# Inverse roots in PSUM columns, three split buffers for Wk, earlier first attends, and a last pair with its own operands and banks

**Trace summary.** The page is one execution under the profiler, slowest core; times in us unless marked ns, Lnnn a source line. Parts: engine busy times, 40 slices in busy tenths (PEclk is TensorE's granted clock), DMA queues, the critical chain, the costliest instruction groups (busy, mean ns, idle before and its releaser), DMA issues.

```text
span 543.3 us, 7797 instructions
## 1 busy us (share of the span) xinstructions
PE 517.0 (95%) x2798; PEld 447.8 (82%) x2798; DVE 372.6 (69%) x763; ACT 275.5 (51%) x510; POOL 256.2 (47%) x202
## 2 busy tenths in 40 slices
PE   9999989999999999998896899999999999999976
PEld 8888867888888888886695798999889899988955
DVE  5786744477998679879549465674767657576295
ACT  6664567667555274344465546354454535545130
POOL 2223245374690000409285734929478392955500
PEclk9999999999999999999899799999999999999988
DMA  7879730114387799942995070551808246120122
GB/s 217 263 242 356 263 119 17 40 39 138 103 301 236 307 319 335 354 161 77 350 357 183 2 232 20 202 187 59 309 21 294 94 167 224 48 88 21 59 77 77
DMA packets 48565, 94.49 MB, mean 174 GB/s; under 512 B 2944, under 2 KB 21504, under 8 KB 48400
## 3 DMA queue, kind: packets, MB, share of 16 engines
q1 hardware_dynamic: 46800, 88.49, 47.0%
q10 hardware_dynamic: 1728, 5.52, 3.0%
HBM read 75.12 MB, written 18.87 MB: 173 GB/s over the span
## 4 chain that ended last, share of the span: by engine, by line
PE 82%; DVE 7%; POOL 4%; ACT 3%; issue 2%; DMA 1%; DVEq 0%; SPq 0%; ACTq 0%
PE ps L1417 25%; PE ps L1493 17%; PE ps L1385 14%; PE ps L1512 12%; PE ps L1454 5%; PE ps L1474 4%; PE ps L1483 3%; POOL art L498 2%; DVE xs L944 1%; PE ps L1501 1%; POOL cn L498 1%; DVE rs L944 1%; DVE xs L1141 1%; POOL wk L498 1%; DMA wq_raw<-in_wq 1%
## 5 line engine op out<-in xcount | busy, mean ns | idle before, releaser
L1417 PE MATMUL ps<-ring,lhs 128*128 128x512 f32 x672 | 153.8, 390 | 0.0
L1417 PEld LDWEIGHTS ps<-ring,lhs 128*128 128x128 f32 x672 | 126.0, 188 | 26.6 <-issue 0.5
L1493 PE MATMUL ps<-art,xnt 128*128 128x288 f32 x768 | 108.6, 298 | 0.6 <-DVE xs L1141 0.5
L1493 PEld LDWEIGHTS ps<-art,xnt 128*128 128x128 f32 x768 | 103.5, 189 | 2.2 <-DVE xs L1141 1.8
L1385 PE MATMUL ps<-wq,wk 128*128 128x512 f32 x384 | 88.4, 390 | 4.0 <-POOL wk L498 3.6
L1385 PEld LDWEIGHTS ps<-wq,wk 128*128 128x128 f32 x384 | 71.7, 188 | 20.4 <-ACT wk L623 3.1
L1512 PE MATMUL ps<-bt,zs 128*128 128x512 f32 x336 | 84.8, 403 | 1.2 <-DVE xs L944 0.7
L1512 PEld LDWEIGHTS ps<-bt,zs 128*128 128x128 f32 x336 | 63.4, 193 | 14.4 <-DVE xs L944 1.1
L498 POOL TENSOR_TENSOR cn<-cn_raw,cn 128x512 fp32r<-128x512 f32 x32 | 42.0, 1334 | 44.0 <-ACT cn L623 44.0
L944 DVE TENSOR_TENSOR ring<-bq,ring 128x512 fp32r<-128x512 f32 x40 | 43.3, 1108 | 17.0 <-ACT ring L623 17.0
L498 POOL TENSOR_TENSOR lhs<-lraw,lhs 128x512 fp32r<-128x512 f32 x24 | 38.8, 1648 | 25.5 <-ACT lhs L623 13.3
(11 more groups left out here) (150 smaller groups left out, 769.8 us busy)
## 6 DMA issues: line engine op xcount, KB each, us to landing
bq<-in_ctx_t SPq DMA_DIRECT2D x8, 1024.0 KB, 8.0
g_scratch<-a SPq DMA_DIRECT2D x8, 1024.0 KB, 5.7
xt<-in_x_t SPq DMA_DIRECT2D x8, 1024.0 KB, 7.1
gb<-g_scratch SPq DMA_DIRECT2D x8, 1024.0 KB, 9.7
xs<-in_x SPq DMA_DIRECT2D x16, 512.0 KB, 4.3
cn_raw<-in_ctx SPq DMA_DIRECT2D x16, 512.0 KB, 8.4
out_x<-xs SPq DMA_DIRECT2D x32, 256.0 KB, 2.1
xbuf<-in_x ACTq DMA_DIRECT2D x10, 512.0 KB, 4.5
```

The source lines that it names most:

```text
L1417: last = nc.tensor.matmul(ps[:, s % 2 * 4 + b, :], lhs[m][:, a, k, b * P:(b + 1) * P], ring[:, k, c, :], start=(k == 0 and q == 0), stop=( ...
L1493: last = nc.tensor.matmul(ps[:, 2 * i + h, 0:ZC], xnt[i][:, a, k, :], art[:, c, k, h, :], start=(n < 2), stop=(n >= 46))
```

**Old kernel.**

| | before |
|---|---|
| time, median of 3 runs | 545.09 us (544.57 to 545.96) |
| time of the profiled execution | 545.35 us |
| its span | 543.3 us |
| TensorE busy, matmuls | 517.0 us, 95% |
| VectorE, ScalarE, GpSimd busy | 372.6, 275.5, 256.2 us |
| share of TensorE in the chain of waits | 82% |
| mean granted TensorE clock | 0.98 |
| read and written in HBM | 75.12 MB and 18.87 MB |

**Computes.**

```python
def attend(text, features, Wq, bq, Wk, bk):
    Q = einsum('btx,dx->btd', text, Wq) + bq
    K = einsum('bpx,dx->bpd', features, Wk) + bk
    attn = softmax(einsum('btd,bpd->btp', Q, K) / sqrt(1024))      # 128 x 128 in each sequence
    return einsum('btp,bpd->btd', attn, features)

def ffn(x, A_w, B_w, Wq_w, keys):            # 64 experts of rank 8, the best 16 are kept
    scores = einsum('bsr,er->bse', einsum('bsd,rd->bsr', x, Wq_w), keys)
    gate = softmax over the 16 largest scores, zero elsewhere
    z = einsum('bsd,nd->bsn', x, A_w)        # n: 512
    return einsum('bsn,on->bso', z * gate (8 columns each), B_w) * 2

x = x + tanh(g_xattn) * attend(layernorm(x), ctx, Wq, bq, Wk, bk)
x = x + tanh(g_ffn) * ffn(layernorm(x), A_w, B_w, Wq_w, keys)
```

**Modification.**

- `wk` has three split buffers instead of two and `wk_raw` four raw ones instead of two. In the last four blocks GpSimd splits the block of Wk ahead of the left operand.
- The inverse root (`rstd_of`) keeps two of its four columns in PSUM, so that each product of two columns has one in SBUF and one in PSUM; the number of operations stays nearly the same. The row maximum of the softmax goes to PSUM too.
- ScalarE splits `art` from slot 11 on, and GpSimd splits all of it ahead of the first `cn`. The first attends stand after chunk 0 of slot 13 instead of chunk 1. Four blocks of `bt` are loaded in slot 12, split by ScalarE ahead of the first squares, and by GpSimd ahead of the `cn` of pair 1, in halves.
- Pair 0: its transposes of z move from the end of the pair into pair 1, the scores of pair 2 move from pair 1 to the end of pair 0, and the second transposes of `xn` for pair 1 write banks 6 and 7 and don't wait for the gate.
- The last pair: both input products run one after the other; its z goes to operands of its own (`zs_end`), its seven output products to seven different banks, those of the pair before partly to other banks than before; the transposes of z stand between output products; ScalarE's exponentials of the gate come before its copies of output products; VectorE's additions are wider (one instruction for two or three half rows) and in another order.

```diff
-        wk = at("wk", 80, [P, 2, 2, H2], f32r)
-        wk_raw = at("wk_raw", 96, [P, 2, H2])
+        wk = at("wk", 80, [P, 3, 2, H2], f32r)
+        wk_raw = at("wk_raw", 96, [P, 4, H2])
...
-        C_OF_SLOT = {1: (0,), 2: (1,), 3: (2,), 4: (3,), 5: (4,), 6: (5,), 7: (6,), 8: (7, 8, 9), 9: (10, 11, 12),
-                     10: (13,), 11: (14,), 12: (15,)}
+        C_OF_SLOT = {1: (0,), 2: (1,), 3: (2,), 4: (3,), 5: (4,), 6: (5,), 7: (6,), 8: (7, 8, 9), 9: (10, 11, 12, 13),
+                     10: (14, 15)}
...
+        zs_end = at("zs_end", 128, [P, 7, 2, 2, P], f32r)
+        zs_end_raw = at("zs_end_raw", 128, [P, 7, 2, 2, P])
...
+        def norm_bank(p):
+
+            return {0: 0, 1: 7}.get(p, 4)
...
+        def zt_bank(p, i):
+            return {0: (2, 5), NPAIR - 1: (4, 2)}.get(p, (4, 5))[i]
+
+        def xt_bank(p, i):
+            return 6 if (p, i) == (1, 1) else 2 * i
+
+        def o_banks(m, p=0):
+            if p == NPAIR - 1:
+                return {P1: 3, P2: 4, P7: 5, P6: 2, P5: 0, P4: 1, P3: 6}[m]
+            if p == NPAIR - 2:
+                return {P1: 7, P7: 5, P2: 6, P6: 0, P5: 1, P4: 6, P3: 7}[m]
...
-                if n >= 2:
-                    sp.wait_ge(wk_lo, n - 1)
-                    sp.wait_ge(v_acc, n - 1)
+                if n >= 4:
+                    sp.wait_ge(wk_lo, n - 3)
+                    sp.wait_ge(v_acc, n - 3)
...
+                        load_bt(P1)
+                        load_bt(P7)
+                        sp.wait_ge(sl_done, Q4 * 12)
+                        load_bt(P2)
+                        load_bt(P6)
...
             for n in range(12, 16):
+                split_wk(n)
                 split_left(0, P1, n - 12, q11)
-                split_wk(n)
...
-                if k == 2:
-                    split_cn(0, 1)
-                if k == 5:
-                    split_cn(0, 0)
+            split_cn(0, 1)
+            split_cn(0, 0)
...
                 pool.wait_ge(bt_hi, m + 1)
-                tt(bt[m][:, 1, :, :], bt_raw[m][:], f(bt[m][:, 0, :, :]), ALU.subtract).then_inc(bt_lo, 1)
+                for k in range(2):
+                    tt(bt[m][:, 1, k, :], bt_raw[m][:, k, :], f(bt[m][:, 0, k, :]), ALU.subtract).then_inc(bt_lo, 1)
 
             split_bt(P1)
-            split_cn(1, 1)
-            split_cn(1, 0)
             split_bt(P7)
             split_bt(P2)
             split_bt(P6)
+            split_cn(1, 1)
+            split_cn(1, 0)
...
+                if s == 11:
+                    act.wait_ge(art_in, 32)
+                    act.wait_ge(c_done, 15)
+                    split_art(range(4))
                 if s == 12:
-                    act.wait_ge(art_in, 32)
-                    split_art(range(3))
                     split_cn(0, 1)
...
+            for m in (P1, P7, P2, P6):
+                split_bt(m)
             square(0, 0)
             square(0, 1)
             normalize(0, 0)
-            split_bt(P1)
...
+                if p == NPAIR - 1:
+                    exp_top(p, 0)
+                    exp_top(p, 1)
...
-            def rstd_of(rs, var, scale, w):
-
-
-                y, v, h, a = (rs[:, c, 0:w] for c in range(4))
-                nc.vector.tensor_scalar(h, var, -0.5 * scale, -0.5 * EPS, ALU.mult, ALU.add)
+            def rstd_of(out_, var, scale, at_, w):
+
+                y, v = (at_[:, c * w:(c + 1) * w] for c in range(2))
+                h, a = (rs_work[:, c, 0:w] for c in range(2))
                 own.done(nc.vector.tensor_scalar(v, var, scale, EPS, ALU.mult, ALU.add))
+                nc.vector.tensor_scalar(h, v, -0.5, None, ALU.mult)
                 own.done(nc.vector.tensor_scalar(a.bitcast(i32), v.bitcast(i32), 1, None, ALU.logical_shift_right))
                 own.done(nc.vector.tensor_scalar(y.bitcast(i32), a.bitcast(i32), -1.0, MAGIC, ALU.mult, ALU.add))
                 for step in range(3):
-                    own.done(tt(a, y, y, ALU.mult))
-                    own.done(tt(a, a, h, ALU.mult))
-                    own.done(nc.vector.scalar_tensor_tensor(y, a, 1.5, y, ALU.add, ALU.mult))
+                    own.done(tt(a, h, y, ALU.mult))
+                    own.done(tt(a, a, y, ALU.mult))
+                    own.done(nc.vector.scalar_tensor_tensor(out_ if step == 2 else y, a, 1.5, y, ALU.add, ALU.mult))
...
+                row_max = ps[:, score_bank(p), 3 * P:3 * P + 2]
+                own.done(nc.vector.tensor_reduce(row_max, logits[:], AX.X, ALU.max))
+                nc.vector.tensor_scalar(neg_max[:], row_max, -SCALE, None, ALU.mult).then_inc(max_done, 1)
...
-                rstd_of(rs2, x_var[:], 1.0 / D, 2)
-                tt(x_shift[:], x_mean[:], rs2[:, 0, :], ALU.mult).then_inc(ln_set, 1)
+                at_ = ps[:, norm_bank(p), 2 * P:2 * P + 8]
+                rstd_of(at_[:, 0:2], x_var[:], 1.0 / D, at_, 2)
+                nc.vector.tensor_copy(rs2[:], at_[:, 0:2])
+                tt(x_shift[:], x_mean[:], at_[:, 0:2], ALU.mult).then_inc(ln_set, 1)
...
+            def add_p1(q):
                 dve.wait_ge(op1_set, q + 1)
-                tt(x_of(q, 0, 0), x_of(q, 0, 0), o_p1[:], ALU.add).then_inc(v11_set, 1)
-                take_o11(q)
-                if then:
-                    top_scores(q + 1, 1)
-                    gate_z(q + 1, 1)
-                take_ou2(q)
+                row = x_of(q, 0).rearrange("p (h n) -> p h n", h=2)
+                tt(row, row, o_p1[:].unsqueeze(1).to_broadcast([P, 2, H2]), ALU.add).then_inc(v11_set, 1)
+
+            def add_p7(q):
+                dve.wait_ge(oe_set, q + 1)
+                own.done(tt(o_e[:], o_e[:], o_p1[:], ALU.add))
+                row = x_of(q, 1).rearrange("p (h n) -> p h n", h=2)
+                tt(row, row, o_e[:].unsqueeze(1).to_broadcast([P, 2, H2]), ALU.add).then_inc(v21_set, 1)
+
+            def add_p6(q):
+                dve.wait_ge(o_done, o_count(q, P6))
+                dve.wait_ge(v11_set, q + 1)
+                dve.wait_ge(v21_set, q + 1)
+                to = xs[q % 3][:].rearrange("p i (h n) -> p (i h) n", h=2)[:, 1:4, :]
+                tt(to, ps[:, o_banks(P6, q), :].unsqueeze(1).to_broadcast([P, 3, H2]), to, ALU.add)\
+                    .then_inc(ou2_set, 1)
...
+            p = NPAIR - 1
+            q = p - 1
+            split_xnt(p, 1)
+            take_o12(q - 1)
+            for i in range(2):
+                top_scores(p, i)
+                gate_z(p, i)
+            add_p1(q)
+            take_o11(q)
...
+            add_p4(q)
+            add_p3(q)
+            add_p1(p)
+            take_o11(p)
+            add_p7(p)
+            add_p6(p)
+            add_p5(p)
+            add_p4(p)
+            add_p3(p)
...
-                    if s == 13 and k == 1:
+                    if s == 13 and k == 0:
+                        pe.wait_ge(c21_set, Q4 * NPR - 2)
+                        attend(0, 0)
                         pe.wait_ge(c21_set, Q4 * NPR)
-                        attend(0, 0)
...
+            for p in range(NPAIR - 1):
+                q = p - 1
+                if p == 0:
+                    pe.wait_ge(ar_lo, KD)
+                    pe.wait_ge(r_lo, 1)
+                pe.wait_ge(xnt_lo, 4 * p + 2)
+                experts_in(p, 0, range(0, 8))
+                if p == 1:
+                    transpose_z(0, 0)
+                    transpose_z(0, 1)
+                if p >= 2:
                     scores(p + 1)
+                experts_in(p, 0, range(8, 40))
+                transpose_probs(p + 1)
+                experts_in(p, 0, range(40, 48))
+                pe.wait_ge(xnt_lo, 4 * p + 4)
+                if p >= 1:
+                    pe.wait_ge(zr_set, 2 * q + 2)
+                attend(p + 1, 0)
+                if p == 0:
+                    pe.wait_ge(c12_set, Q4 * NPR)
+                if p >= 2:
+                    pe.wait_ge(o21_set, q)
+                attend(p + 1, 1)
                 if p >= 1:
                     if p >= 2:
                         pe.wait_ge(o12_set, q)
                     out_product(q, P1)
+                pe.wait_ge(x1_set, 2 * (p + 1) + 1)
+                experts_in(p, 1)
+                if p == 0:
+                    pe.wait_ge(pt_lo, 2)
+                    scores(2)
                 if p >= 1:
+                    pe.wait_ge(x1_set, 2 * (p + 1) + 2)
                     out_product(q, P7)
                     out_product(q, P2)
                     pe.wait_ge(op1_set, q + 1)
                     out_product(q, P6)
+                pe.wait_ge(zg_set, 2 * p + 1)
+                transpose_xn(p + 1, 0)
                 if p >= 1:
                     pe.wait_ge(oe_set, q + 1)
                     out_product(q, P5)
                     pe.wait_ge(o11_set, q + 1)
                     out_product(q, P4)
+                if p > 0:
                     pe.wait_ge(zg_set, 2 * p + 2)
+                transpose_xn(p + 1, 1)
                 if p >= 1:
                     pe.wait_ge(ou2_set, q + 1)
```

(98 more changed lines are left out.)

202 lines of the change are left out of this document (44 added, 158 removed).

**Effect.** Run time went down by 3.5%.

| | before | after |
|---|---|---|
| time, median (lowest to highest) | 545.02 us (544.57 to 545.96) | 525.79 us (525.25 to 526.57) |
| ratio to before, 95% interval | 1 | 0.9646 (0.9627 to 0.9666) |
| time of the profiled execution | 545.35 us | 526.23 us |
| its span | 543.3 us | 524.4 us |
| TensorE busy, matmuls | 517.0 us | 510.5 us |

The account below looks back on a forecast made before the run. TensorE was taken to bound the kernel, with its idling and the clock lost around gaps to win. Terms 3 (Wk) + 4.5 (first attends) + 6 (pairs 0 and 1) + 3 (end) = 16.5 us, to 528.6 us, range 523 to 536.

Parts of the forecast that it names:

- What bounds the kernel: Whole kernel: TensorE, busy 517.0 of 543.3 us; the gain is its idling taken out plus clock lost around gaps.
- Wk, 3 us predicted: TensorE's four waits for GpSimd's halves of Wk, 3.6 us in all; more buffers let the split run ahead: 3 us.
- First attends, 4.5 us predicted: First attends: 3.1 us wait for cn's split and slow running (4.55 against 2.97 us) should both go: 4.5 us.
- Pairs 0 and 1, 6 us predicted: Pair 0 to 1: 7.4 us wait for zg; PSUM root, pair 2's scores, ungated bank gain 7, less 1 for moved work.
- The end, 3 us predicted: Last pair: TensorE runs through without its 2.4 us wait, but VectorE's additions then set the end: 3 us, not 6.
- strongest way to slower: ScalarE's B splits delay the first norm, GpSimd splits the second pair's ctx later; 6 us each, other gains half: 547 us.

**Why the prediction was right.**

The main cause of the 19.2 us is that TensorE, which bounds the kernel, stands 13.9 us instead of 26.3 us and works at a higher granted clock (0.994 instead of 0.98 on average), so that the same matmuls take 6.5 us less. The largest part of it, 8.8 us, lies between pairs 0 and 1, and there the new order of TensorE's work did most: with only that order put back the kernel took 532.75 us instead of 525.79, and 6.2 of the 8.8 us came back in that stretch. The earlier splits rest on the inverse root in PSUM, and so does a part of what the order brings: with the root put back into SBUF alone the kernel took 540.47 us, 14.7 us more. By itself, in the kernel before, the root in PSUM was worth nothing (ratio 0.9991, 0.9973 to 1.001).

Point by point:

- **What bounds the kernel.** The prediction took TensorE's gaps and the clock behind them as all there was to win. It held: of the 18.9 us between the spans of the two traces (543.3 and 524.4 us) 12.4 are gaps, and the 6.5 us of busy time are what the clock explains (517.0 us x 0.98 and 510.5 us x 0.994 are both 507 us).
- **Wk, 3 us predicted.** The third split buffer, the two more raw ones and the new order of the last splits take the 3.6 us of waiting away, and the second stage starts 4.7 us earlier. With these put back together the kernel took 530.90 us, 5.1 us more, and was 3.6 us later at the start of the second stage. The mechanism was right, the term too small: it took off from the 3.6 us of waits, where nothing stood in the way of the whole. The rest of the 4.7 us, 1.1, no run isolates.
- **First attends, 4.5 us predicted.** Measured 4.7 us in that stretch. GpSimd's split of A ahead of the context's block took the 3.1 us of waiting away; with the splits of A put back the wait came back as 4.8 us and the kernel took 531.98 us. The chunk less is the small part: with it put back the kernel took 527.16 us, too little to be clear by the times alone, and the next stretch began 1.1 us later in the trace. Not foreseen was a new wait of 1.3 us in slot 11 for the probabilities, as ScalarE there stands for the transfer of A ahead of its other work (A lands at 224.3 us); with the splits of A put back that wait was 0.2 us.
- **Pairs 0 and 1, 6 us predicted, 8.8 measured.** The prediction named the root in PSUM, the scores of pair 2 as a filling of the gap, and the transposes that need no gate, and expected the root in PSUM to take away what two small products had been held up, 4.60 us together. This last is the step that failed. The products did fall to 0.35 us beside a running GpSimd, but in the kernel before that alone brought nothing: the next steps of VectorE with their data in SBUF, those of the gate, were held up in their place (2.00 and 2.30 us), and TensorE waits for the gate. They are held up in the new kernel too (0.93 and 1.23 us, beside splits of half the length), and it was the order that made this harmless: the scores of pair 2 (3.73 us) fill the gap, and the second transposes go to a bank that needs no gate. With the old order TensorE waited 3.3 us for a gate that was ready 0.2 us later than in the new kernel, and its next transposes took 1.97 us instead of 1.04. Of the 8.8 us in this stretch, 6.2 came back with the old order alone, 4.7 with the root in SBUF alone, and 7.6 with both, so the two overlap. The other 1.2 us neither brings; they may come from GpSimd's splits of B in halves, and earlier, and no run puts those back, so that this stays open.
- **What the root in PSUM is for.** The prediction gave it a price only between pairs 0 and 1. Its worth lies mostly elsewhere: the change moves GpSimd's splits of A onto the root of slot 11 and those of B onto the root of pair 0. With the root in SBUF, TensorE waited 7.95 us for the probabilities in slot 11 instead of 1.29 us; of the 14.7 us, 8.4 were lost by the first attends, 1.7 in the norm of pair 0 and 4.7 in that of pair 1. With the splits of A back in slot 12 the root in SBUF still cost 8.7 us (540.64 against 531.98 us). There slot 11 loses nothing, but the norm of pair 0 loses more, as one step of the root stands 4.16 us beside the splits of B.
- **The end, 3 us predicted, 1.2 won.** That VectorE's additions would set the end was right (TensorE is done at 518.1 us, VectorE at 521.6 us), and the last 42 products fell from 12.20 to 9.96 us. Missed was that the last pair now waits for both splits of `xn` before its first input product; that is 2.1 us of standing, and in half of the executions profiled a lower clock behind it. With the second wait put after the first half of these products the kernel took 522.73 us, 3.1 us less. The term was too large by a cost that stood in the diff.

The total came out near the forecast since two terms were too small (by 1.7 and 2.8 us) and one too large (by 1.8 us). That the sum was only 2.7 us off is in part luck.

The prediction's strongest way to slower was that ScalarE's four blocks of B ahead of the first squares hold up the first norm, and that the second pair's context is split too late. Neither came: from the first attends to the first transposes of `xn` it takes 11.0 us in the new kernel and 11.4 in the one before, and the second pair's context is split by 267.5 us, 5.4 us ahead of its use. The price it gave, 547 us, isn't what its terms give either: with two costs of 6 us and half of the 16.5 us of gains it is 545.1 + 12 - 8.25 = 548.8 us.

The Trainium skill, page "SBUF — State Buffer", section "Who interferes with whom", says that a VectorE instruction with two SBUF inputs contends with a GpSimd instruction that reads SBUF, that one in a 2-port mode contends with GpSimd too, that whoever issues first has the ports for the whole instruction while the other "fully blocks", and that an instruction with at most one SBUF input outside those modes doesn't contend. By that rule the root with one column of each product in PSUM is free of GpSimd, and the traces agree: beside GpSimd's splits, two products on 2 columns take 0.35 us with one column in PSUM and 2.44 us with both in SBUF.

**What to carry to other kernels.**

When a small chain of VectorE steps is held up by GpSimd, look at the steps behind it before pricing its repair: here, freeing one link moved the hold to the next that works in SBUF, and what counts is the whole chain up to what the bound engine waits for. What helped here was to give the bound engine something to do in the meantime. And a part that measures nothing alone can still be what makes others possible: undo it in the finished kernel, beside adding it to the old one, before calling it idle.

**What the runs showed of the hardware.**

- Small VectorE steps (1 to 64 columns, 0.16 to 0.26 us alone) mostly took 0.9 to 1.3 us beside a run of GpSimd splits of 1.3 us each, and up to 2.3 us beside splits of 2.3 us: about what was left of a GpSimd instruction. This held for products of two SBUF columns and for most `tensor_scalar` steps with input and output in SBUF (one of 0.16 us was not held up); with input or output in PSUM the same steps of the root took 0.15 to 0.18 us.
- VectorE doesn't always get its turn at the next end of a GpSimd instruction: one `tensor_scalar` on 2 columns took 4.16 us, until a run of five splits had ended.
- Behind the same stop of TensorE of 2.1 us, the granted clock fell in four of eight profiled executions (96 products in 14.54 to 14.57 us, at 0.89 in the new kernel) and not in the other four (13.04 to 13.07 us).
